# DLRM tower on one core: eleven looked-up tables, resident rows and columns, and unrolled tiles

## The chip, the cores and the metric

The kernel runs on one core of a Trainium2 chip. The metric is the device time of the whole kernel in microseconds (us). A core has five engines that work at the same time, each from its own instruction queue: TensorE (PE; its weight loads are PEld), VectorE (DVE), ScalarE (ACT), GpSimd (POOL) and SyncE (SP, which here only issues transfers). They wait for each other by semaphores. Sixteen DMA engines move data between the chip's memory and the on-chip buffers.

## The reference

26 embedding tables of 1,000 to 125,000 rows of 128 floats, a batch of 512, and three dense layers:

```python
e = jnp.stack([tbl_0[ids[:, 0]], ..., tbl_25[ids[:, 25]]], axis=1)       # 512 x 26 x 128
combined = jnp.concatenate([dense[:, None, :], e], axis=1)               # 512 x 27 x 128
interactions = jnp.einsum('bfd,bgd->bfg', combined, combined)            # 27 x 27 per sample
z = concat([dense, interactions[:, iu, ju]], axis=1)                     # 351 pairs above the diagonal
h = concat([z, dense], axis=1)                                           # 512 x 607
h = relu(h @ W_top1 + b_top1); h = relu(h @ W_top2 + b_top2)             # 512, then 256 wide
y = h @ W_top3                                                           # 512 x 1
```

## The kernel before

The batch is cut into 4 tiles of 128 samples. Two ways lead from an id to a column of `cols`, the array [128 dims, 27 features, 128 samples] that the products of pairs read.

**Looked up on TensorE** (8 tables, `LOOKED_UP`, of 8 or 10 chunks of 125 rows, 70 chunks in all), for all four tiles at once, before the first tile. SP loads the ids of the table, copied to 125 partitions (`ids_wide`, L218), and the table itself as 120 + 5 partitions (L220, L223), into a ring of `TBUF` = 4 buffers. DVE compares the ids with the row number of each chunk (`one_hot`, L554); for the last two chunks of a table ACT does it in two steps (`distance` L450, `one_hot` L461). ACT rounds the table (`table_high` L503) and DVE makes the rest (`table_low` L558). Then PE multiplies each chunk twice, high and low, 512 columns each (L303), and ACT copies the sum to `looked_up` (L439); a further ACT copy places a tile's share in `cols` (L468).

**Gathered by GpSimd** (18 tables, 72 indirect transfers of 128 rows, L278), tile by tile into one buffer `rows`, which is filled again when PE has transposed it (the wait on `group_transposed`). The gathered rows and the dense features are transposed in 6 groups of up to 4 (L324) and copied from PSUM to `cols` by ACT (L434) or DVE (L544). Some groups of the first two tiles run between the lookups.

**A tile**: `gram` (L337) makes the 27 x 27 products of each sample, 128 fp32 matmuls of two instructions each, all into one pair of banks `ps_gram`. DVE transposes the result (L568), ACT packs the pairs (L474), PE transposes them (L347), ACT copies them (L479). Layer 1 is L352 (dense part) and L357, ACT's relu L493, layer 2 L390 with the samples as rows; DVE adds the bias (L576) and does relu, the product with `w3` and the row sum in one instruction (L579). SP stores the result of a tile as 128 partitions of one float each (L209), and waits until it has landed (L211). Tile 0 is written out, tiles 1 and 2 are a hardware loop (`Fori`) on PE, ACT and DVE, and tile 3 is written out. Group transposes of the next tile lie between the layers (`WHERE_FIRST`, `WHERE`). The weights are loaded by SP behind the last table (L229 to L237); PE's first `gram` waits for `w_dense_sum` (L597).

## Time and profile before

| | us |
|---|---|
| median of 3 runs | 145.77 (144.71 to 151.08) |
| profiled execution, first to last instruction | 144.2 |
| busy: PE, DVE, ACT, POOL | 112.0, 54.9, 53.2, 79.2 |
| start of the first lookup matmul, of `gram` of tile 0, 1, 2, 3 | 12.5, 61.9, 76.5, 98.4, 120.0 |
| mean granted TensorE clock, share of full speed | 0.877 |

The times of a timeline are microseconds from the span's start. In its rows the square brackets hold the idle time of that engine ahead of the row and what ended it. Instructions of one kind in a row are merged (x8). Matmuls are pipelined: the step from one start to the next is the cost of one, not its duration.

### The profile page before, as it was taken

What the parts mean: (1) busy time and instruction counts of PE and PEld (TensorE: products, weight loads), DVE (VectorE), ACT (ScalarE), POOL (GpSimd) and SP (SyncE); (2) the same over time, 40 slices, a digit from 0 to 9 for tenths busy, and PEclk for the clock granted to TensorE, in tenths of its full rate; (3) what the DMA queues carried; (4) which work ended last, traced back from release to release, by engine and by line L of the source; (5) the groups of instructions that cost most, each with busy time, mean ns of one, the idle gap of its engine ahead of it and who ended that gap; (6) DMA issues with size and microseconds to landing.
All of it is one profiled execution on the core that took longest, in us unless ns stands there. A gap on an engine that the chain in (4) does not pass through costs nothing.

```text
span 144.2 us, 3421 instructions
## 1 busy us (share of the span) xinstructions
PE 112.0 (78%) x1430; PEld 92.8 (64%) x1434; DVE 54.9 (38%) x103; ACT 53.2 (37%) x98; POOL 79.2 (55%) x80
## 2 busy tenths in 40 slices
PE   6905948599999499789999987499559998698700
PEld 2204736488787377589899977368439997597600
DVE  4063657789479573010708440320003042040100
ACT  3053475875976749300750072210002721013200
POOL 2878778878877872058779777777775000000000
PEclk9985799789999959999999999758965999959985
DMA  2999776669599864202122275224531000000000
GB/s 51 201 218 215 178 215 178 196 186 225 150 242 238 219 191 129 57 23 59 41 57 59 41 43 47 74 71 34 51 63 55 0 0 5 0 5 5 0 0 0
DMA packets 7699, 13.76 MB, mean 95 GB/s; under 512 B 2647, under 2 KB 3927, under 8 KB 7687
## 3 DMA queue, kind: packets, MB, share of 16 engines
q1 hardware_dynamic: 5382, 8.86, 23.9%
q0 software_dynamic: 2304, 4.72, 17.1%
q8 instruction: 9, 0.15, 0.6%
q14 instruction: 4, 0.02, 0.1%
HBM read 13.58 MB, written 0.00 MB: 94 GB/s over the span
## 4 chain that ended last, share of the span: by engine, by line
PE 35%; DMA 20%; SPq 19%; issue 10%; ACT 4%; another core or an unknown queue 3%; DVE 3%; DVEq 0%; ACTq 0%
PE ps_gram L337 15%; DMA table<-in_tbl 13%; DMA w_sb<-in_w 7%; PE bank L357 6%; PE bank L390 5%; SPq L235 5%; SPq L223 4%; SPq L220 4%; PE bank L352 3%; PE ps_cols L324 3%; SPq L234 3%; PE ps_cols L390 1%; SPq L218 1%; ACT cols L434 1%
## 5 line engine op out<-in xcount | busy, mean ns | idle before, releaser
L278 POOL DMA_INDIRECT rows<-in_tbl,ids_now x72 | 78.3, 1088 | 30.6 <-issue 21.4
L303 PE MATMUL bank<-one_hot,table_high 125*128 125x512 f32 x70 | 31.2, 446 | 11.9 <-DVE table_low L558 9.7
L337 PE MATMUL ps_gram<-cols 128*27 128x27 f32 x1024 | 28.2, 291 | 6.6 <-issue 4.6
L337 PEld LDWEIGHTS ps_gram<-cols 128*27 128x27 f32 x1024 | 26.8, 212 | 8.7 <-issue 7.6
L303 PE MATMUL bank<-one_hot,table_low 125*128 125x512 f32 x70 | 30.1, 430 | 0.0
L554 DVE TENSOR_SCALAR one_hot<-ids_wide,row_of 125x512 fp32r<-125x512 int32 x54 | 22.2, 482 | 10.7 <-DMA ids_wide<-in_ids_lookup 10.6
L303 PEld LDWEIGHTS bank<-one_hot,table_high 125*128 125x128 f32 x70 | 15.0, 214 | 17.0 <-issue 13.5
L434 ACT ACTIVATE cols<-ps_cols 128x512 f32<-128x512 f32 (+1 forms) x12 | 6.1, 519 | 35.8 <-PE ps_gram L337 21.9
L568 DVE STREAM_TRANSPOSE inter<-ps_gram 128x704 f32<-128x704 f32 (+2 forms) x12 | 6.6, 599 | 29.9 <-PE ps_gram L337 29.9
L303 PEld LDWEIGHTS bank<-one_hot,table_low 125*128 125x128 f32 x70 | 15.0, 215 | 3.2
L450 ACT ACTIVATE distance<-ids_wide,row_of 125x512 f32<-125x512 int32 x16 | 10.7, 716 | 11.0 <-DMA ids_wide<-in_ids_lookup 10.9
L558 DVE TENSOR_TENSOR table_low<-table,table_high 125x1024 fp32r<-125x1024 f32 (+1 forms) x8 | 10.6, 1328 | 8.4 <-ACT table_high L503 8.4
L324 PE MATMUL ps_cols<-identity,rows 128*128 128x128 f32 x76 | 12.6, 287 | 0.8 <-issue 0.8
L357 PE MATMUL bank<-pairs,w_pairs_sb 117*128 117x128 f32 (+1 forms) x96 | 12.6, 276 | 0.4 <-ACT pairs L479 0.4
L503 ACT ACTIVATE table_high<-table 125x1024 fp32r<-125x1024 f32 (+1 forms) x8 | 9.1, 1139 | 10.2 <-DMA table<-in_tbl 10.2
L544 DVE COPY cols<-ps_cols 128x512 f32<-128x512 f32 (+1 forms) x12 | 6.6, 552 | 15.0 <-issue 7.1
L357 PEld LDWEIGHTS bank<-pairs,w_pairs_sb 117*128 117x128 f32 (+1 forms) x96 | 11.6, 191 | 0.6 <-ACT pairs L479 0.6
L324 PEld LDWEIGHTS ps_cols<-identity,rows 128*128 128x128 f32 x76 | 9.9, 150 | 3.1 <-issue 1.5
L461 ACT ACTIVATE one_hot<-distance,one 125x1024 fp32r<-125x1024 f32 x8 | 9.1, 1141 | 0.0
L390 PE MATMUL bank<-w_sb,h_cols 128*128 128x256 f32 x24 | 7.6, 471 | 2.0 <-ACT h_cols L493 2.0
L474 ACT ACTIVATE packed<-inter 128x117 f32<-128x117 f32 x12 | 4.4, 400 | 10.2 <-DVE inter L568 10.2
L288 PE MATMUL bank<-zeros 128*128 128x512 bf16 x16 | 6.6, 576 | 1.7 <-DVE ones_row L585 1.4
(41 smaller groups left out, 58.3 us busy)
## 6 DMA issues: line engine op xcount, KB each, us to landing
table<-in_tbl SPq DMA_DIRECT2D x5, 480.0 KB
ids_wide<-in_ids_lookup SPq DMA_DIRECT2D x8, 250.0 KB
table<-in_tbl SPq DMA_DIRECT2D x3, 600.0 KB
rows<-in_tbl,ids_now POOLq DMA_INDIRECT x72
w_pairs_sb<-in_w_pairs SPq DMA_DIRECT2D x1, 702.0 KB
w_dense<-in_w_dense SPq DMA_DIRECT2D x1, 512.0 KB
w_sb<-in_w SPq DMA_DIRECT2D x1, 512.0 KB
rows<-in_dense SPq DMA_DIRECT2D x4, 64.0 KB
```

The lines of the kernel that those rows point to most:

```text
L278: nc.gpsimd.indirect_dma_start(out=rows[:, f - FIRST, :], out_offset=None, in_=tables[GATHERED[n]][:, :], in_offset=bass.IndirectOffsetOnA ...
L303: last = nc.tensor.matmul(ps_lookup[i % 2][:, :], part[i % PBUF][:, c, :], one_hot[i % NBUF][:, c, :], start=c == 0 and part is table_high ...
L324: last = nc.tensor.transpose(ps_cols[g % 2][:, i, :], rows[:, f - FIRST, :], identity[:, :])
L337: last = nc.tensor.matmul(ps_gram[32 * j:32 * j + FEATS, q // (Q // 2), at:at + FEATS], cols[:, :, p], cols[:, :, p], start=True, stop=Tru ...
L357: return nc.tensor.matmul(ps_h1[n], w_pairs_sb[0:k, c, 128 * n:128 * (n + 1)], pairs[0:k, c, :], start=False, stop=c == CHUNKS - 1)
L390: last = nc.tensor.matmul(ps_h2_last if last_tile else ps_h2, h1_cols[:, n, :], w2_sb[:, n, :], start=n == 0 and not last_tile, stop=n == ...
L434: nc.scalar.activation(cols[:, GROUPS[g][0]:GROUPS[g][-1] + 1, :], ps_cols[g % 2][:, 0:len(GROUPS[g]), :], ACT.Copy).then_inc(cols_by_act, 1)
L450: nc.scalar.activation(distance[:, n, :], ids_wide[:, i, :], ACT.Square, scale=-1.0, bias=row_of[COUNTS[i]][:, first + n:first + n + 1])\
L461: nc.scalar.activation(one_hot[i % NBUF][:, COUNTS[i] - ACT_CHUNKS:COUNTS[i], :], distance[:, :, :], ACT.Relu, scale=-1.0, bias=one[:, :]) ...
L503: nc.scalar.activation(table_high[n % PBUF][:, 0:COUNTS[n], :], table[n % TBUF][:, 0:COUNTS[n], :], ACT.Copy).then_inc(high_ready, 1)
L554: nc.vector.tensor_scalar(one_hot[i % NBUF][:, n, :], ids_wide[:, i, :], row_of[c][:, n:n + 1], None, ALU.is_equal).then_inc(one_hot_by_dv ...
L558: nc.vector.tensor_tensor(table_low[i % PBUF][:, 0:c, :], table[i % TBUF][:, 0:c, :], table_high[i % PBUF][:, 0:c, :].bitcast(fp32), ALU.s ...
```

## The change

Eleven tables are worked on PE: nine (5 of 8 chunks, then 4 of 10) for all tiles, and two of 10 chunks (`LATE`) for tiles 2 and 3 alone, with 256 columns. The two are gathered for tiles 0 and 1. GpSimd's gathers become 2 x 17 + 2 x 15 = 64, and the transposed features 2 x 18 + 2 x 16 = 68 instead of 76. `rows` and `cols` hold all four tiles, so a gather waits for nothing but the ids, and a lookup's sum is copied to `cols` directly. `one_hot` is a ring of 16 chunks (before: 3 x 10), `table_low` has 2 buffers. The ids of the first two tables are loaded as one row and spread over the partitions by a matmul, and the first table comes in three parts, the second in two. The load of a table now waits for the last use of the buffer by PE. The wide ids go to 128 partitions, the tables to 112 + 13. There is no loop; PE's order is two `gram`, then layers of tiles 0 and 1, then tile by tile. Layers 2 and 3 have the samples as columns, layer 3 is on PE, and `y` is one partition, stored in two transfers. ACT and DVE wait for the weights before the second late lookup. The diff, cut to its core:

```diff
-LOOKED_UP = [3, 15, 0, 4, 5, 16, 19, 22]
...
+LOOKED_UP = [3, 15, 16, 19, 22, 0, 4, 5, 6]
+LATE = [7, 10]
+LATE_FROM = 2
+GATHERED = LATE + [n for n in range(TABLES) if n not in LOOKED_UP + LATE]
+NL, NT, NGA = len(LOOKED_UP), len(LATE), len(GATHERED)
+ON_PE = LOOKED_UP + LATE
...
+DENSE = NL + NT
+ORDER = [n + 1 for n in ON_PE] + [0] + [n + 1 for n in GATHERED[NT:]]
...
+FIRST_GROUP = NL + GROUP if NT else DENSE + GROUP
+GROUPS = [[list(range(NL if t < LATE_FROM else DENSE, FIRST_GROUP))] +
+          [list(range(f, min(f + GROUP, FEATS))) for f in range(FIRST_GROUP, FEATS, GROUP)] for t in range(TILES)]
...
 LP = 125
-LP_MAIN = 120
+LP_MAIN = 112
...
+PARTS = [[(0, 2), (2, 4), (4, c)] if i == 0 else [(0, 4), (4, c)] if i == 1 else [(0, c)]
+         for i, c in enumerate(COUNTS)]
...
+SPREAD = 2
+AT = {}
+for g_, i_ in enumerate([1, 2, 4, 5, 6]):
+    AT[0, g_] = i_
+for g_, i_ in enumerate([7, 8, "mid0", "late1", "gram1"]):
+    AT[1, g_] = i_
+for g_, i_ in enumerate(["layers0", "layers0", "layers1", "gram2", "gram2"]):
+    AT[2, g_] = i_
+for g_, i_ in enumerate(["layers2", "layers2", "gram3", "gram3", "gram3"]):
+    AT[3, g_] = i_
+SEQUENCE = [(t, g) for t in range(TILES) for g in range(NG)]
...
+            def load_ids_wide(i):
+                n = columns(i).stop - columns(i).start
+                sp.dma_start(ids_wide[i % TBUF][:, columns(i)],
+                             ids_lookup[i:i + 1, columns(i)].to_broadcast([128, n])).then_inc(ids_wide_loaded[i], 16)
+            sp.dma_start(ids_rows[:, :, :], ids_gather.rearrange("p (n t) -> p n t", t=TILES)).then_inc(ids_loaded, 16)
+            for i in range(NALL):
                 if i >= TBUF:
-                    sp.wait_ge(low_ready, i - TBUF + 1)
...
-                if i == 0:
-                    load_ids(1)
-                    load_dense(0)
+                    sp.wait_ge(one_hot_used, BEFORE[i - TBUF + 1])
+                if i >= SPREAD:
+                    load_ids_wide(i)
+                for k in range(len(PARTS[i])):
+                    if (i, k) != (0, 0):
...
+            sp.dma_start(w3_sb[:, :], w3[:, :]).then_inc(weights_loaded, 16)
+            y_out = out.rearrange("n a -> a n")
+            at = LAST * ROWS
+            sp.wait_ge(y_ready, LAST)
+            sp.dma_start(y_out[:, 0:at], y[:, 0:at]).then_inc(out_stored, 16)
+            sp.wait_ge(y_ready, TILES)
+            sp.dma_start(y_out[:, at:BATCH], y[:, at:BATCH]).then_inc(out_stored, 16)
...
+            for t in range(TILES):
+                for g, feats in enumerate(GROUPS[t]):
+                    for f in feats:
+                        if f == DENSE:
+                            continue
+                        n = gather_of(f)
+                        nc.gpsimd.indirect_dma_start(
+                            out=rows[:, n, t, :], out_offset=None, in_=tables[GATHERED[n]][:, :],
+                            in_offset=bass.IndirectOffsetOnAxis(ap=ids_rows[:, n, t:t + 1], axis=0),
+                        ).then_inc(group_gathered[t, g], 16)
...
-                last.then_inc(lookup_summed, 1)
-            def transpose_group(g, t):
-                feats = GROUPS[g]
-                if g == DENSE_GROUP:
-                    pe.wait_ge(dense_loaded, 16 * (t + 1))
-                    pe.wait_ge(group_gathered[g], 16 * (len(feats) - 1) * (t + 1))
-                else:
...
+            def gram(t, between):
+                done = NG * (t + 1)
+                pe.wait_ge(cols_by_act, (done + 1) // 2)
+                pe.wait_ge(cols_by_dve, done // 2)
+                pe.wait_ge(lookup_copied, NL if t < LATE_FROM else NALL)
+                if t >= 2:
+                    pe.wait_ge(h2_ready, K2 * (t - 1))
                 for q in range(Q):
-                    at = q % (Q // 2) * FEATS
+                    if q == HALF:
+                        between()
+                    at = q % HALF * FEATS
                     for j in range(QUADS):
                         p = Q * j + q
-                        last = nc.tensor.matmul(ps_gram[32 * j:32 * j + FEATS, q // (Q // 2), at:at + FEATS],
-                                                cols[:, :, p], cols[:, :, p], start=True, stop=True,
+                        last = nc.tensor.matmul(ps_gram[t % 2][32 * j:32 * j + FEATS, q // HALF, at:at + FEATS],
+                                                cols[:, t, :, p], cols[:, t, :, p], start=True, stop=True,
                                                 tile_position=(0, 32 * j))
                 last.then_inc(gram_ready, 1)
...
+            def layers(t, between):
+                for n in range(K1):
+                    layer1_dense(t, n, start=n % 2 == 0)
+                pe.wait_ge(inter_ready, len(TRANSPOSED) * (t + 1))
+                pe.wait_ge(packed_ready, CHUNKS * (t + 1))
+                for c in range(CHUNKS):
+                    last = transpose_pairs(t, c)
+                last.then_inc(pairs_transposed, 1)
+                between()
+                pe.wait_ge(pairs_ready, t + 1)
+                for half in range(2):
+                    for c in range(CHUNKS):
+                        for n in range(2 * half, 2 * half + 2):
+                            last = layer1(t, c, n)
+                    last.then_inc(h1_summed, 1)
+                for n in range(K1):
+                    if n % 2 == 0:
+                        pe.wait_ge(h1_ready, H1_BEFORE[t] + n // 2 + 1)
+                    if n == 0 and t > 0:
+                        pe.wait_ge(y_ready, t)
+                    for m in range(K2):
+                        last = layer2(t, n, m)
+                        if n == K1 - 1:
+                            last.then_inc(h2_summed, 1)
...
+            pe.wait_ge(zeros_ready, 1)
...
-            pe.sem_inc(group_transposed, NG)
-            for n in range(NL):
-                look_up(n)
-                for k in range(NG + AHEAD):
-                    if AFTER[k] == n:
-                        transpose_group(k % NG, k // NG)
-            pe.wait_ge(gram_pads_ready, 1)
+            for i in range(NL):
+                look_up(i)
+                transposes_at(i)
+            gram(0, lambda: transposes_at("mid0"))
+            for i in range(NL, NALL):
+                transposes_at(f"late{i - NL}")
+                look_up(i)
+            transposes_at("gram1")
+            gram(1, lambda: None)
+            transposes_at("layers0")
             pe.wait_ge(w_dense_ready, 1)
-            def transpose_at(n, t, where):
-                for g in where:
-                    if where[g] == n:
-                        transpose_group(g, t + 1)
-                        if n == 4 and g == NG - 1:
-                            keep_warm(WARM_GRAM)
-                if n == 0 and where is WHERE:
-                    keep_warm(WARM_LAYERS)
-            gram(0)
-            pe.wait_ge(lookup_copied, NL)
-            layers(0, lambda n: transpose_at(n, 0, WHERE_FIRST))
-            with pe.Fori(1, TILES - 1) as t:
-                transpose_at(-1, t, WHERE)
-                gram(t)
-                layers(t, lambda n: transpose_at(n, t, WHERE))
-            gram(TILES - 1)
-            layers(TILES - 1, lambda n: None, last_tile=True)
+            pe.wait_ge(lookup_copied, NALL)
+            layers(0, lambda: None)
+            transposes_at("layers1")
+            layers(1, lambda: layer3(0))
+            transposes_at("gram2")
+            gram(2, lambda: None)
+            transposes_at("layers2")
+            layers(2, lambda: layer3(1))
+            transposes_at("gram3")
+            gram(3, lambda: layer3(2))
+            layers_last(3)
+            layer3(3)
...
             def copy_lookup(i):
-                act.wait_ge(lookup_summed, i + 1)
-                nc.scalar.activation(looked_up[:, i, :], ps_lookup[i % 2][:, :], ACT.Copy).then_inc(lookup_copied, 1)
+                act.wait_ge(one_hot_used, BEFORE[i + 1])
+                tiles = slice(0 if i < NL else LATE_FROM, TILES)
+                nc.scalar.activation(cols[:, tiles, i, :], lookup_at(i).rearrange("p (t n) -> p t n", n=ROWS),
+                                     ACT.Copy).then_inc(lookup_copied, 1)
...
+            def copy_ids(i):
+                act.wait_ge(ids_spread, i + 2)
+                nc.scalar.activation(ids_wide[i][0:LP, :], spread_at(i), ACT.Copy).then_inc(ids_copied, 1)
...
+            act.wait_ge(weights_loaded, 6 * 16)
+            copy_groups_at("mid0")
+            for i in range(NL, NALL):
+                if i > NL:
+                    measure_distance(i)
+                    split_high(i, [0])
+                    one_hots_by_distance(i)
+                copy_groups_at(f"late{i - NL}")
+            for i in range(NL, NALL):
+                copy_lookup(i)
+            copy_groups_at("gram1")
+            pack(0)
+            copy_groups_at("layers0")
+            copy_pairs(0)
+            pack(1)
+            layer1(0)
+            copy_groups_at("layers1")
+            layer2(0)
+            copy_pairs(1)
...
+                def one_hots(a, b):
+                    for n in range(a, min(b, c - ACT_CHUNKS)):
+                        if BEFORE[i] + n >= SLOTS:
+                            dve.wait_ge(one_hot_used, BEFORE[i] + n - SLOTS + 1)
+                        if i == 0 and n < PARTS[0][0][1]:
...
+                for k, (a, b) in enumerate(PARTS[i]):
+                    one_hots(a, b)
+                    if k == 0 and i >= LOWBUF:
+                        dve.wait_ge(one_hot_used, BEFORE[i - LOWBUF + 1])
+                    dve.wait_ge(high_ready, PARTS_BEFORE[i] + k + 1)
...
+            def finish(t):
+                dve.wait_ge(y_summed, t + 1)
+                nc.vector.tensor_copy(y[:, t * ROWS:(t + 1) * ROWS], y_at(t)).then_inc(y_ready, 1)
...
+            dve.wait_ge(ids_first_loaded, 16)
+            for i in range(SPREAD):
+                nc.vector.tensor_copy(ids_float[:, i, :], ids_first[:, i * BATCH:(i + 1) * BATCH])\
+                  .then_inc(ids_float_ready, 1)
...
             dve.wait_ge(weights_loaded, 6 * 16)
             nc.vector.tensor_tensor(w_dense_sum[:, :], w_dense_2[:, 0, :], w_dense_2[:, 1, :], ALU.add)\
               .then_inc(w_dense_ready, 1)
```

## Rows read from the trace of the kernel before

**Rows 1.** Windows, all engines: busy us (count), PE clock, DMA share, GB/s

```profile
20.00:50.00 30.00, 25.43 (x110) 20.27 (x110) 22.56 (x44) 20.95 (x27) 23.69 (x21) 0.94 0.79 206
62.00:76.00 14.00, 13.93 (x311) 13.07 (x311) 3.21 (x6) 4.81 (x14) 10.71 (x11) 1.00 0.19 50
```

**Rows 2.** Timeline of PE: start, us, the lookups

```profile
12.50 0.76 PE L303 MATMUL bank<-one_hot,table_high 125*128 125x512 f32 x1 [5.49 <-DVE table_low L558]
21.32 0.40 PE L303 MATMUL bank<-one_hot,table_high 125*128 125x512 f32 x1
21.56 0.39 PE L303 MATMUL bank<-one_hot,table_low 125*128 125x512 f32 x1
```

**Rows 3.** Timeline of ACT and DVE while lookups run

```profile
33.32 1.34 ACT L450 ACTIVATE distance<-ids_wide,row_of 125x512 f32<-125x512 int32 x2
36.02 1.27 ACT L503 ACTIVATE table_high<-table 125x1280 fp32r<-125x1280 f32 x1 [1.36 <-DMA table<-in_tbl]
37.67 0.59 ACT L439 ACTIVATE looked_up<-bank 128x512 f32<-128x512 f32 x1
38.15 1.15 ACT L461 ACTIVATE one_hot<-distance,one 125x1024 fp32r<-125x1024 f32 x1
...
32.95 3.26 DVE L554 TENSOR_SCALAR one_hot<-ids_wide,row_of 125x512 fp32r<-125x512 int32 x8 [0.20 <-DMA ids_wide<-in_ids_lookup]
37.32 1.49 DVE L558 TENSOR_TENSOR table_low<-table,table_high 125x1280 fp32r<-125x1280 f32 x1 [1.12 <-ACT table_high L503]
43.89 0.68 DVE L544 COPY cols<-ps_cols 128x512 f32<-128x512 f32 x1
```

**Rows 4.** Waits by engine and releaser: total us, times, longest

```profile
ACT distance L450 <- DMA ids_wide<-in_ids_lookup: 10.9, 7, 4.4
```

**Rows 5.** Timeline of SP's queue: first issue, and that of one table

```profile
0.74 0.38 SPq L201 DMA_DIRECT2D ids_now<-in_ids_gather  x1
...
13.63 5.33 SPq L220 DMA_DIRECT2D table<-in_tbl  x1
```

**Rows 6.** Timeline of PE: gram of tiles 0 to 3

```profile
61.88 6.46 PE L337 MATMUL ps_gram<-cols 128*27 128x27 f32 x256 [1.42 <-DVE w_dense_sum L597]
75.94 0.60 PE L324 MATMUL ps_cols<-identity,rows 128*128 128x128 f32 x4
76.47 6.44 PE L337 MATMUL ps_gram<-cols 128*27 128x27 f32 x256
98.42 4.02 PE L337 MATMUL ps_gram<-cols 128*27 128x27 f32 x154
119.95 3.91 PE L337 MATMUL ps_gram<-cols 128*27 128x27 f32 x154 [0.43 <-DVE cols L544]
```

**Rows 7.** Waits of SP: total us, times, longest

```profile
SPq L211 <- DMA out_y<-y: 29.1, 4, 7.9
```

**Rows 8.** Timeline: the first store, and three idle stretches behind stores

```profile
81.06 0.35 SPq L209 DMA_DIRECT2D out_y<-y  x1
92.04 0.96 ACT L493 ACTIVATE h_cols<-bank 128x128 f32<-128x128 f32 x4 [4.63 <-remote]
...
97.11 39.89 SPq L209 DMA_DIRECT2D out_y<-y  x3
...
103.82 0.21 PE L337 MATMUL ps_gram<-cols 128*27 128x27 f32 x1 [1.38 <-issue]
...
125.25 2.89 PE L337 MATMUL ps_gram<-cols 128*27 128x27 f32 x102 [1.39 <-issue]
```

**Rows 9.** Timeline of POOL: the first gather, released by its ids

```profile
3.58 1.10 POOL L278 DMA_INDIRECT rows<-in_tbl,ids_now  x1 [1.90 <-issue]
```

**Rows 10.** Timeline of DVE: the last tile

```profile
128.17 1.65 DVE L568 STREAM_TRANSPOSE inter<-ps_gram 128x704 f32<-128x704 f32 x3 [8.28 <-PE ps_gram L337]
136.21 0.42 DVE L579 SCALAR_TENSOR_TENSOR h_w<-ps_cols,w_sb 128x256 f32<-128x256 f32 x1 [6.39 <-PE ps_cols L390]
```

**Rows 11.** Groups by line and form, GpSimd's gathers

```profile
L278 POOL DMA_INDIRECT rows<-in_tbl,ids_now x72 | 78.3, 1088 | 30.6 <-issue 21.4 <-DMA ids_now<-in_ids_gather 4.8 <-PE ps_cols L324 4.4
```

More of the change, by code:

```diff
@@ L194, in inter_pairs, with by_act, copies_before, load_table_part @@
                            [list(inter_at.ap[0]), [33, CHUNK_F], [32, SHIFTS]])
+        def by_act(s):
+            return s % 2 == 0
+        def copies_before(s):
+            return s // 2
+        H1_BEFORE = [2 * t for t in range(TILES)]
+        PAIRS_BEFORE = list(range(TILES))
+        def load_table_part(queue, i, k):
+            c = COUNTS[i]
+            a, b = PARTS[i][k]
+            main = tables[ON_PE[i]][0:c * LP_MAIN, :].rearrange("(p c) d -> p c d", c=c)
+            rest = tables[ON_PE[i]][c * LP_MAIN:, :].rearrange("(p c) d -> p c d", c=c)
+            queue.dma_start(table[i % TBUF][0:LP_MAIN, a:b, :], main[:, a:b, :]).then_inc(table_loaded[i][k], 16)
+            queue.dma_start(table[i % TBUF][LP_MAIN:LP, a:b, :], rest[:, a:b, :]).then_inc(table_loaded[i][k], 16)
         block = ctx.enter_context(nc.Block())
@@ L294, in look_up @@
-                pe.wait_ge(low_ready, i + 1)
-                if i >= 2:
-                    pe.wait_ge(lookup_copied, i - 1)
-                for c in range(COUNTS[i]):
-                    if c < COUNTS[i] - ACT_CHUNKS:
-                        pe.wait_ge(one_hot_by_dve, sum(COUNTS[:i]) - i * ACT_CHUNKS + c + 1)
-                    else:
-                        pe.wait_ge(one_hots_by_act, i + 1)
-                    for part in (table_high, table_low):
-                        last = nc.tensor.matmul(ps_lookup[i % 2][:, :], part[i % PBUF][:, c, :],
-                                                one_hot[i % NBUF][:, c, :],
-                                                start=c == 0 and part is table_high,
-                                                stop=c == COUNTS[i] - 1 and part is table_low)
@@ new lines, in copy_pairs, with layer1 @@
+            def copy_pairs(t):
+                act.wait_ge(pairs_transposed, t + 1)
+                nc.scalar.activation(
+                    pairs[0:CHUNK, :, :],
+                    ps_gram[t % 2][0:CHUNK, 0, 0:CHUNKS * ROWS].rearrange("p (c n) -> p c n", n=ROWS),
+                    ACT.Copy).then_inc(pairs_ready, 1)
+            def layer1(t):
+                if t > 0:
+                    act.wait_ge(h2_summed, K2 * t)
+                for half in range(2):
+                    act.wait_ge(h1_summed, H1_BEFORE[t] + half + 1)
+                    nc.scalar.activation(h1_cols[:, 2 * half:2 * half + 2, :], ps_h1[half][:, 0:2, :],
+                                         ACT.Relu).then_inc(h1_ready, 1)
@@ new lines, in _ @@
+            act.dma_start(ids_first, ids_lookup[0:SPREAD, :].rearrange("(a t) n -> a (t n)", a=1))\
+               .then_inc(ids_first_loaded, 16)
+            load_table_part(act, 0, 0)
+            split_high(0, [0])
+            copy_ids(0)
+            split_high(0, [1])
+            copy_ids(1)
+            split_high(0, [2])
+            measure_distance(0)
+            one_hots_by_distance(0)
+            for n in range(1, NL + 2):
+                if n < NALL and n <= NL:
+                    measure_distance(n)
+                    split_high(n, range(len(PARTS[n])))
+                if n >= 2:
+                    copy_groups_at(n - 2)
```

555 lines of the change are left out of this document (273 added, 282 removed).

## The prediction

> **What bounds the kernel now.** I read the windows first. Two stretches look alike on PE and are not. While the lookups run (20 to 50 us) PE is busy 25.4 of 30 us, the DMA engines carry 206 GB/s at a mean share of 0.79, and DVE and ACT are busy 22.6 and 21.0 us. In the steady part of tile 0 (62 to 76 us) PE is busy 13.93 of 14 us at full clock, DMA is at 0.19 and DVE and ACT have slack [rows 1]. So stage one is fed by transfers and preparation, stage two is PE alone.
>
> The timeline of PE gives the marks of stage one: first lookup matmul at 12.50 us and a step of 0.24 us between two [rows 2]; the stage ends with the first `gram` at 61.88 [rows 6]. The 140 matmuls are 33.6 us of work in a stretch of 49. The waits say what is late: ACT alone waits 10.9 us for wide ids [rows 4], and SP is held 5.33 us in the issue of one table because its queue is full [rows 5].
>
> In stage two tile 0 takes 76.47 - 61.88 = 14.59 us from `gram` to `gram`, tile 1 takes 21.95, tile 2 21.53 [rows 6]: the same work, 14.3 us lost in two tiles. The stalls follow the stores. SP waits 29.1 us for four stores of 128 single floats, 7.3 us each [rows 7]. The first is issued at 81.06, and ACT stands 4.63 us up to 92.04; behind the next two (the row that begins at 97.11 merges the last three; the second of them follows tile 2, at 119.7) PE stands inside `gram` in pieces from 102.4 to 106.6, of which the first is 1.38 us, and once for 1.39 us, with "issue" as the reason [rows 8], which is no semaphore of the program. While a store is on its way, something that the engines need from memory comes late; I take this to be their instructions. The last store's 7.6 us (from 136.21 + 0.42 [rows 10] to the span's end at 144.2) are the kernel's tail.
>
> **The change part by part.**
>
> *Head.* POOL's first gather starts at 3.58, right after its ids landed [rows 9]; the small row of first ids should land as early. Then five short steps of about 0.45 us each (ids to float, spread, compare, high part, low part): first lookup at about 6. Table 0 ends later, through ACT's queue: five pieces of high parts and id copies (2.4 us), distance 1.34, one-hot 1.15 [rows 3], so 3.6 + 1.3 + 4.9 = 9.8 us. Bounds: 8 to 12.5 (nothing gained).
>
> *Nine tables.* Per table ACT issues distance 1.34, high 1.18 for 10 chunks (1.0 for 8), lookup copy 0.48, one-hot 1.15 [rows 3]: 4.0 us for 8 chunks, 4.15 for 10, and 0.48 for a group now and then. DVE: 0.41 a comparison (3.26 for 8), low 1.49, so 4.75 for 10 chunks and below 4 for 8, and 0.68 per group copy [rows 3]. PE: 3.8 and 4.8, and 0.53 per group of four transposes [rows 2, 6]. So with data there ACT paces the 8-chunk tables and DVE and PE the 10-chunk ones. Table 8 is prepared at 9.8 + 4 x 4.05 + 4 x 4.75 + 2 x 0.68 = 46.4; lookup 4.6, copies 1.0: `gram` of tile 0 at 52.0, against 61.88 with one table less. The 16-slot ring lets DVE run over a table ahead, and the load's later release (last use by PE, not `table_low`) still leaves three tables in flight, so I cost both at nothing; without that cover they cost up to 0.5 us a table.
>
> Is the data there? Up to table 8: 5.12 MB of tables, 1.84 of wide ids, 0.26 dense = 7.2 MB, beside gathers of 64 KB every 1.28 us (51 GB/s). At 206 GB/s this takes 7.2 / 0.155 = 46.6 us, too slow; at full share, 206 / 0.79 = 261 GB/s [rows 1], it takes 34 us. Before, a fifth of the engines' time was idle while SP's queue was full [rows 5], which means that some engines were full and others not. The new partition counts (128, 112 + 13 for 125, 120 + 5) can even this out, and I take 261.
>
> The Trainium skill, page "DMA: Bandwidth & Descriptors", section "Why a DMA increments its semaphore by 16 and not by 1", says that a transfer runs on the largest number of engines up to 16 that divides its slowest dimension. By that the wide ids went over 5 engines and the tables over 15, and now go over 16. An estimate from it for a 10-chunk table: the fullest engine carried 50 + 40 + 5 = 95 KB and now some 56, so the pace of the loads would fall by two fifths; the trace's 0.79 with a full queue fits, but no row here shows single engines.
>
> *Late tables.* 40 matmuls of 256 columns. The trace has 512 columns at 0.24 us and 128 x 128 transposes at 0.13 [rows 2, 6]; I take half of 0.24, since a weight load fits into 0.13: 4.8 us (9.6 if the columns save nothing). Second late table: ACT and DVE wait for the weights first, and behind that wait stand its comparisons, high and low parts, and the copies of tile 1's groups. Late tables, ids and weights are 3.3 MB, 15.5 us at 210 GB/s net behind table 8: in by about 54. PE comes to it at 52 + 6.4 + 0.5 + 2.4 + 0.5 = 61.8; DVE's rest (sum 0.7, copy 0.7, comparisons, low 1.5) is done then. No wait.
>
> *Tiles.* Gram 0 to end of gram 3 is three tiles and a gram: 3 x 14.59 + 6.4 = 50.2. Transposes: 42 instead of 57 in it, -2.0. Late lookups +4.8. What the group transposes hid between the layers is now exposed: one copy of all pairs (0.65, three times), in tile 2 DVE's 1.65 us and the packing behind gram less the dense matmuls (1.2), and group copies ahead of grams 1 to 3 (2.5 in all): +5.7. Layer 2 has the same work the other way round (16 of 128 columns for 8 of 256), three layer-3 products are +0.5. The stalls (14.3) go with three of the stores. Sum 59.2: gram 3 ends at 111.2. The two `gram` in a row with double banks hide DVE's transposes and packing of tiles 0 and 1; without that, +2.
>
> *End.* From the end of gram 3, at 128.1, to 136.21 layers 1 and 2 of the last tile took 8.1 us [rows 10]. Two relus, layer 3 and a small copy replace 0.42 us of DVE: 9.4. `y` is ready at 120.6. Its store is one run of 512 bytes. Between 7.6 (single floats) and 2.8 (issue of the first ids at 0.74 to their use at 3.58 [rows 5, 9]) I take 2.5 to 2.8: a single run is near the latter. The span ends at 123.2.
>
> The same page, section "Specifications", says that pieces under 512 B are read, modified and written back; by it the old stores paid this 128 times and the new last one not at all, and the sum would be as it stands; no row here shows a store of another size.
>
> The profiled span is 144.2, the median 145.77, so 1.5 lies around it: **124.5 us**. Gathers: 64 x (1.09 + 0.30) + 3.6 + 2 = 95 us for the last to land [rows 11], needed at about 103.
>
> **The rivals.**
> - *A, as above*: 124.5; its own range 117 to 131 (head +-2, late columns +4.8, exposed waits +-3).
> - *B, transfers keep 206 GB/s.* For it: the rate is all that a row shows. Table 8 lands at 48, gram 0 starts at 57 (+5); weights land at 69, the second late table is ready at 74 against 67 (+7): 137.
> - *C, the stalls are not the stores'* but come from gathers, which run until 85 to 95 also after. For it: two of three stalls fall beside gathers. Against: tile 0 has gathers and none, tile 3 has none and stalls. One tile's loss, 7.4: 132.
> - *D, slower: fetching straight code.* If the stalls belong to code that is new to PE, all of it is new now: one of up to 4.6 us for each gram and each tile's layers, eight are +37: 161. It decides from five stalls on (23 us against the gain of 21). Against: grams of tiles 0 and 1 run unbroken (x256) on first-met code [rows 6].
> - *E, the change doesn't feed PE*: gathers slow to 1.65 us each beside denser DVE work, the last lands at 111 instead of 95 and tile 3 waits 8: 132.
>
> **How the numbers follow.** A 0.67, B 0.12, C 0.10, D 0.06, E 0.05. The range has A's low end, and reaches up to B: 117 to 137; outside lie D and tails of A and B, 0.15 to 0.2. Faster by over 2% (about what a measurement of this kernel can tell from no change) needs under 142.9: A, B, C, E but for a tail, 0.92; slower 0.05, same 0.03.
>
> **What would show it.** Right: first lookup near 6, gram of tile 0 near 52, no idle time over 1 us within grams, DMA share and rate both up in the lookups, last store landed within 3 us. Wrong: ACT still waiting some 10 us for wide ids (B); "issue" gaps in grams beside gathers (C) or after them (D); waits of PE for `rows` (E); PE waiting for `table_low` of the second late table (the weights' gate).

## The result, and the profile after

| | before | after |
|---|---|---|
| median, us | 147.61 (144.71 to 151.08) | 126.87 (126.78 to 127.83) |
| profiled execution, first to last instruction | 144.2 | 124.9 |
| busy: PE, DVE, ACT, POOL | 112.0, 54.9, 53.2, 79.2 | 109.6, 68.9, 65.8, 81.1 |
| first lookup matmul | 12.5 | 6.8 |
| start of `gram` of tile 0, 1, 2, 3 | 61.9, 76.5, 98.4, 120.0 | 53.2, 68.8, 90.8, 108.0 |
| mean granted TensorE clock | 0.877 | 1.000 |

The time falls to 0.875 of before, with an interval of 0.866 to 0.884. I forecast 124.5, between 117 and 137. Some executions of each kernel are over 1.5% longer than its fastest: ratios and intervals leave them out (two of the four of before, so that 0.875 is 127.1 over 145.2), and so do the differences called "like for like" below, while the medians keep them.

The windows of the kernel after, in the two stretches of [rows 1] (columns as there):

```profile
20.00:50.00 30.00, 27.82 (x130) 22.43 (x129) 28.56 (x56) 26.40 (x35) 25.12 (x17) 1.00 0.99 234
62.00:76.00 14.00, 12.88 (x310) 12.40 (x310) 10.50 (x13) 4.65 (x8) 11.58 (x8) 1.00 0.14 36
```

While the lookups run, the DMA engines are now busy all the time (0.99 against 0.79), and DVE is busy 28.6 of 30 us. Stage one is full on three sides at once: transfers, DVE and PE.

The timeline of PE, the lines that answer to [rows 2] and [rows 6]:

```profile
6.76 0.47 PE L362 MATMUL ps_gram<-one_hot,table_high 125*128 125x512 f32 x1 [0.61 <-DVE table_low L696]
...
53.24 3.36 PE L399 MATMUL ps_gram<-cols 128*27 128x27 f32 x128 [1.27 <-ACT cols L525]
57.11 0.66 PE L377 MATMUL ps_cols<-identity,rows 128*128 128x128 f32 x4 [0.51 <-DMA rows<-in_tbl,ids_rows]
57.70 0.39 PE L399 MATMUL ps_gram<-cols 128*27 128x27 f32 x7
58.63 3.14 PE L399 MATMUL ps_gram<-cols 128*27 128x27 f32 x121 [0.54 <-issue]
61.70 0.38 PE L362 MATMUL ps_h<-one_hot,table_high 125*128 125x256 f32 x1
61.93 0.28 PE L364 MATMUL ps_h<-one_hot,table_low 125*128 125x256 f32 x1
...
65.37 0.36 PE L362 MATMUL ps_h<-one_hot,table_high 125*128 125x256 f32 x1 [0.56 <-issue]
...
68.78 6.41 PE L399 MATMUL ps_gram<-cols 128*27 128x27 f32 x256 [0.56 <-issue]
...
90.77 6.47 PE L399 MATMUL ps_gram<-cols 128*27 128x27 f32 x256 [0.61 <-ACT cols L519]
...
108.00 3.21 PE L399 MATMUL ps_gram<-cols 128*27 128x27 f32 x125 [0.56 <-issue]
```

The grams of tiles 1 and 2 run unbroken (x256); that of tile 3 is cut only by the four small matmuls of `layer3`. The pauses of [rows 8], over 1 us within a gram, are gone.

The waits, the lines that answer to [rows 4] and [rows 7], with DVE's for the weights:

```profile
DVE w_dense L731 <- DMA w_sb<-in_w: 7.5, 1, 7.5
...
ACT table_high L565 <- DMA table<-in_tbl: 3.0, 5, 1.1
...
SPq L116 <- DMA out_y<-y: 0.8, 1, 0.8
```

ACT's 10.9 us for wide ids have no successor, and SP's 29.1 us for stores have shrunk to 0.8.

The span lost 19.3 us: 8.6 up to the first gram (61.88 to 53.24, with one table more in it), 4.8 from there to the end of gram 3 (66.2 to 61.5, with two late tables in it), and 6.1 in the tail behind the ready `y` (7.6 to 1.5); the last tile's layers cost 0.2 more (8.5 to 8.7).

### The profile page after: what moved, and what is told of

Its sections match the earlier page's. It is cut to its first block, busy times and chain, and to the rows that moved or that the text cites. A ratio compares the mean times of both kernels' runs of the same rounds, so it can differ in the third digit from the quotient of the medians.

```text
span 124.9 us, 3601 instructions
## 1 busy us (share of the span) xinstructions
PE 109.6 (88%) x1525; PEld 93.5 (75%) x1525; DVE 68.9 (55%) x125; ACT 65.8 (53%) x107; POOL 81.1 (65%) x72
## 4 chain that ended last, share of the span: by engine, by line
PE 44%; POOL 31%; issue 10%; DMA 8%; DVE 3%; ACT 3%; ACTq 0%
POOL rows L333 31%; PE ps_gram L399 18%; PE ps_h L413 8%; DMA rows<-in_tbl,ids_rows 6%; PE ps_gram L417 6%; PE ps_cols L377 3%; DVE inter L707 3%; PE ps_h L362 2%; PE ps_h L364 2%; DMA ids_rows<-in_ids_gather 2%; PE ps_h L408 1%; ACT pairs L578 1%; PE ps_gram L405 1%; PE ps_gram L413 1%; ACT packed L573 1%
## 5 line engine op out<-in xcount | busy, mean ns | idle before, releaser
L333 POOL DMA_INDIRECT rows<-in_tbl,ids_rows x64 | 80.3, 1254 | 20.4 <-issue 19.2
L362 PE MATMUL ps_gram<-one_hot,table_high 125*128 125x512 f32 x80 | 32.1, 401 | 4.5 <-DVE table_low L696 2.7
L364 PE MATMUL ps_gram<-one_hot,table_low 125*128 125x512 f32 x80 | 31.2, 391 | 0.0
L399 PE MATMUL ps_gram<-cols 128*27 128x27 f32 x1024 | 26.5, 292 | 3.5 <-issue 1.7
L688 DVE TENSOR_SCALAR one_hot<-ids_wide,row_of 125x512 fp32r<-125x512 int32 (+1 forms) x76 | 29.6, 463 | 0.0
L362 PEld LDWEIGHTS ps_gram<-one_hot,table_high 125*128 125x128 f32 x80 | 15.0, 188 | 9.8 <-issue 5.7
L540 ACT ACTIVATE distance<-ids_wide,row_of 125x512 f32<-125x512 int32 (+1 forms) x22 | 15.1, 736 | 5.7 <-issue 4.8
L565 ACT ACTIVATE table_high<-table 125x1280 fp32r<-125x1280 f32 (+3 forms) x14 | 15.9, 1145 | 3.3 <-DMA table<-in_tbl 3.0
L364 PEld LDWEIGHTS ps_gram<-one_hot,table_low 125*128 125x128 f32 x80 | 15.0, 188 | 2.8
L696 DVE TENSOR_TENSOR table_low<-table,table_high 125x1280 fp32r<-125x1280 f32 (+3 forms) x14 | 15.5, 1110 | 2.8 <-ACT table_high L565 2.0
L552 ACT ACTIVATE one_hot<-distance,one 125x1024 fp32r<-125x1024 f32 (+1 forms) x11 | 11.8, 1068 | 1.4 <-PE ps_gram L364 0.9
```

What stands on the lines that cost most here:

```text
L333: nc.gpsimd.indirect_dma_start(out=rows[:, n, t, :], out_offset=None, in_=tables[GATHERED[n]][:, :], in_offset=bass.IndirectOffsetOnAxis(a ...
L362: nc.tensor.matmul(lookup_at(i), table_high[i % HBUF][:, c, :], hot, start=c == 0, stop=False)
L364: nc.tensor.matmul(lookup_at(i), table_low[i % LOWBUF][:, c, :], hot, start=False, stop=c == COUNTS[i] - 1).then_inc(one_hot_used, 1)
L399: last = nc.tensor.matmul(ps_gram[t % 2][32 * j:32 * j + FEATS, q // HALF, at:at + FEATS], cols[:, t, :, p], cols[:, t, :, p], start=True, ...
L540: nc.scalar.activation(distance[:, n, 0:n_cols], ids_wide[i % TBUF][0:LP, columns(i)], ACT.Square, scale=-1.0, bias=row_of[COUNTS[i]][:, f ...
L565: nc.scalar.activation(table_high[i % HBUF][:, a:b, :], table[i % TBUF][:, a:b, :], ACT.Copy).then_inc(high_ready, 1)
```

## The experiments

Each kernel was timed in three rounds, with the kernel before beside it on the same chip. The medians of before were 151.6, 150.85 and 148.05 us in the three groups (runs 1 to 4, 5 to 8, 9 to 12), so what is compared stands in one group wherever it could. Below, S stands for "the stores make the stalls", L for "the loop makes them", K for "the partition counts set the rate of the transfers", P for "the gathers bound it", and M for "what PE reads with gaps slows the other engines".

### 1 and 2: are the stalls the stores' or the loop's?

Run 1 is the kernel before without the stores of tiles 0 to 2; `y` of these tiles is not written:

```diff
-                    store(t - 1)
+                    sp.wait_ge(y_ready, t)
+                    sp.sem_inc(y_free, 1)
```

> The kernel before with one edit: the stores of tiles 0, 1 and 2 are left out (those rows of the output are not written); the last tile's store stays. Theory S (the store of 128 single floats, while it is under way, holds up instruction fetch): the three stalls go, tiles 1 and 2 take about 14.6 us instead of 22 each, the clock dips behind them go too, and the time falls by 12 to 16 us, to about 132. Rival L (the stalls come from the hardware loop, whose code is fetched anew): no change, within 1 us. Rival G (they come from GpSimd's gathers): no change either.

Run 2 is the kernel before with its three `Fori` (PE, ACT, DVE) and POOL's written out:

```diff
-            with pe.Fori(1, TILES - 1) as t:
+            for t in range(1, TILES - 1):
```

> The kernel before with its hardware loops on PE, ACT, DVE and GpSimd written out, nothing else. Theory S: the stalls stay, since the four stores stay; time within 2% of before, tiles 1 and 2 near 22 us. Rival L (refetch of the loop's code): both stalls go, 10 to 14 us less. If new code itself stalls PE (rival D of the prediction): slower by 2 us or more.

Measured: 138.59 (137.12 to 139.86) and 153.18 (150.52 to 154.55) against 151.6; like for like, 138.1 and 150.5 against the one run of 146.31. The timeline of PE in run 2, gram of tile 2:

```profile
94.84 3.36 PE L337 MATMUL ps_gram<-cols 128*27 128x27 f32 x126
102.83 0.21 PE L337 MATMUL ps_gram<-cols 128*27 128x27 f32 x1 [4.62 <-issue]
104.92 0.21 PE L337 MATMUL ps_gram<-cols 128*27 128x27 f32 x1 [1.88 <-issue]
106.16 0.21 PE L337 MATMUL ps_gram<-cols 128*27 128x27 f32 x1 [1.04 <-issue]
107.41 0.21 PE L337 MATMUL ps_gram<-cols 128*27 128x27 f32 x1 [1.04 <-issue]
```

The store of tile 1 was issued at 94.46 in this run. Without a loop the pauses are still there (12.1 us within grams in this execution, against 4.6 in that of before); without the stores all four grams ran unbroken (x256, from 61.52, 76.37, 94.75 and 114.63). S holds for the pauses, and L falls, and so does a cause in the gathers, which all remained in run 1. Run 2 is slower than before by 1.6 us (medians) or 4.2 (like for like, one run each), so a small cost of code without a loop is not excluded.

S does not hold in its size. Stores left out gain 8.2 us like for like, 6.9 by the spans of the two profiled executions (137.3 against 144.2), and 13.0 only by the medians. Tiles 1 and 2 take 18.4 and 19.9 us, not the 14.6 that I had expected. PE's timeline of run 1:

```profile
94.17 0.65 PE L325 MATMUL ps_cols<-identity,rows 128*128 128x128 f32 x4 [2.30 <-DMA rows<-in_tbl,ids_now]
94.75 6.45 PE L338 MATMUL ps_gram<-cols 128*27 128x27 f32 x256
109.51 0.65 PE L325 MATMUL ps_cols<-identity,rows 128*128 128x128 f32 x4 [2.16 <-DMA rows<-in_tbl,ids_now]
110.00 3.44 PE L391 MATMUL bank<-w_sb,h_cols 128*128 128x256 f32 x8
```

The last gather starts at 110.62, against 109.69 in the kernel before: with the pauses gone PE now waits 4.5 us for gathered rows, and behind the second wait layer 2 takes 3.44 us instead of 1.89, with a mean granted clock of 0.91 in tile 2. The pauses had hidden this.

Run 2 also bears on the Trainium skill, page "Runtime: NRT & Kernel Launch", section "Instruction fetch mechanics", which says that a taken branch can break the prefetch and that kernels prefer full unrolling: here unrolling gained nothing.

### 3: the small stores put back into the kernel after

Each tile's `y` is laid out as 128 single floats with gaps and stored when it is ready; SP waits until it has landed, as before.

```diff
-        y = sb("y", [1, BATCH])
+        y = sb("y", [1, 2, ROWS, 2])
...
+            for t in range(TILES):
+                sp.wait_ge(y_ready, t + 1)
+                sp.dma_start(y_out[:, t * ROWS:(t + 1) * ROWS], y[:, t % 2, :, 0], ...)
+                sp.wait_ge(out_stored, 16 * (t + 1))
```

> The changed kernel with one edit: y is stored after each tile as 128 pieces of one float, from a source with a step of two floats, as four stores with a wait for each. Theory S: the last store takes 7 us instead of 1.4 (tail +5 to +6) and the other three bring back stalls of 1 to 5 us each, in the layers or gram 4 to 8 us behind a store: 136 to 146. Rival L: only the tail comes back, +6 us, 132 to 133. If the size of the pieces has nothing to do with it: within 1 us of the changed kernel.

Measured: 135.47 (133.06 to 139.25), 8.6 over the 126.87 of the kernel after (6.6 like for like); just under the range. Its PE timeline, gram of tiles 0, 1 and 2:

```profile
59.99 3.15 PE L397 MATMUL ps_gram<-cols 128*27 128x27 f32 x121 [2.51 <-issue]
...
71.23 6.39 PE L397 MATMUL ps_gram<-cols 128*27 128x27 f32 x256 [0.56 <-issue]
...
93.20 5.70 PE L397 MATMUL ps_gram<-cols 128*27 128x27 f32 x215 [0.61 <-ACT cols L517]
100.11 1.22 PE L397 MATMUL ps_gram<-cols 128*27 128x27 f32 x41 [1.21 <-issue]
```

The profiled execution is 9.8 us longer than that of the kernel after (134.7 against 124.9). The tail makes 5.4 of it (6.9 us from `y` at 127.80 to the end, against 1.5). Another 2.45 are there before any store (gram 1 at 71.23 against 68.78), and what is left for the three stores in the middle is 1.9, some 0.6 each. A pause of 1.21 us falls in gram 2, 11 us behind the issue of the first store (87.49); whether it is that store's is open. So a store costs here what I expected in the tail, and under 1 us instead of several in the middle. The 2.51 us in gram 0 have no store near them, so stores are not the only cause of "issue": the last transfers of tables and weights are landing then (DMA share 0.70 from 56 to 60).

### 4, 5 and 6: the partition counts

Run 4 is the kernel before with the counts of the change, run 6 the kernel after with the old ones, run 5 the kernel after once more.

```diff
-LP_MAIN = 120
+LP_MAIN = 112
-        ids_wide = sb("ids_wide", [LP, NL, BATCH], i32)
+        ids_wide = sb("ids_wide", [128, NL, BATCH], i32)
```

> The kernel before with the new partition counts alone: tables as 112 + 13 partitions instead of 120 + 5, wide ids on 128 instead of 125. Theory K (uneven spreading over the DMA engines held the loads back): DMA share in the lookups rises from 0.79 towards 1 and the rate from 206 towards 230 to 260 GB/s, gram of tile 0 starts 3 to 8 us earlier and the time falls by as much. Rival: the rate was bound elsewhere (by memory or by the size of pieces): the share and rate stay, within 1 us of before.

> The changed kernel unedited, as the measure for the three runs beside it on this chip: 126.5 to 128.

> The changed kernel with the partition counts of before: tables as 120 + 5, wide ids on 125. Theory K (the counts set the pace of the loads): the rate in the lookups falls to about 205 GB/s, gram of tile 0 starts near 60 instead of 53, the weights and with them the second late table come late: 10 to 14 us slower, rival B's 137. If the counts matter only beside the order of before: under 2 us.

Measured: run 4 141.73 (136.81 to 143.31) against 151.6, 9.9 less (9.5 like for like); run 5 127.4 (125.11 to 128.09); run 6 140.34 (135.99 to 143.66), 12.9 more than run 5 (11.9 like for like). The windows of run 4:

```profile
15.00:40.00 25.00, 25.00 (x120) 20.69 (x120) 24.23 (x47) 23.32 (x31) 20.43 (x16) 1.00 1.04 252
```

the same stretch of the kernel before:

```profile
15.00:40.00 25.00, 20.50 (x84) 16.10 (x84) 18.46 (x36) 17.29 (x22) 19.82 (x18) 0.90 0.71 190
```

and of run 6, to be held against the 0.99 and 234 GB/s of the kernel after:

```profile
20.00:50.00 30.00, 25.40 (x97) 19.93 (x96) 23.69 (x46) 22.34 (x29) 23.91 (x21) 0.83 0.72 188
```

Both ways the counts alone move the share of busy engines between about 0.7 and 1.0, and PE's granted clock moved with it (0.90 to 1.00, and 1.00 to 0.83): with the old counts PE ran part of the time at the lower of its two levels (1.2 GHz). The clock does not follow the share alone: in run 9 below it is 0.92 from 15 to 40 us at a share of 1.04. Run 4 starts gram 0 at 47.93, 13.9 us before [rows 6], where I expected 3 to 8. Run 9 has the same counts and starts it at 51.60, 10.3 us before, so single executions differ here by some 4 us. By the rule of the Trainium skill that the prediction weighed ("DMA: Bandwidth & Descriptors", "Why a DMA increments its semaphore by 16 and not by 1"), the counts decide on how many engines a transfer runs; the traces agree, with 0.71 to 1.04. Of run 4's 13.9 us some 4 are given back later: PE waits 1.50 and 0.77 for gathered rows ahead of the grams of tiles 1 and 2, and the stores still make pauses in three grams, of which the longest is

```profile
113.87 0.36 PE L337 MATMUL ps_gram<-cols 128*27 128x27 f32 x2 [3.19 <-issue]
```

### 9: both cures on the kernel before

> The kernel before with two edits together: the new partition counts, and the stores of tiles 0 to 2 left out (those rows of the output are not written). Stage one ends near 48 us as with the counts alone. If stalls and loads are all that matters: 48 + 4 x 14.6 + 12 + 8, near 124, level with the changed kernel. Theory P (72 gathers of 1.3 to 1.5 us, each waiting for its row buffer): the last gather ends at 105 to 112 whatever PE does, PE waits for rows in tiles 1 and 2 (4.5 us with the stores alone left out), and the time is 130 to 135.

Measured: 131.39 (130.44 to 133.55), ratio 0.891 (0.880 to 0.902), where stalls and loads alone would have given 124. Like for like the two gain 9.5 and 8.2 us separately, 17.7 in sum, and 16.1 together (147.2 to 131.1). The waits of this run name what keeps it from 124:

```profile
PE ps_cols L325 <- DMA rows<-in_tbl,ids_now: 10.1, 8, 4.3
```

The last of 72 gathers is issued at 104.36, and all four grams are unbroken. P holds: with data and stores cured, PE of the old kernel waits 10.1 us for gathered rows. Two edits of a few lines thus bring the time to 0.891 of before, where the whole change brings it to 0.875 (0.842 by the one run of the second group): they are between seven and nine tenths of its gain. What remains, some 3 to 6 us, is all that resident rows, eleven tables, the spread ids, the new order and the 6 us of tail bring together; no run takes these apart but for the late tables and the spread ids below.

### 7, 12 and 11: none, ten and three late tables

Run 7 drops the late tables (nine for all tiles, 68 gathers), run 12 makes ten for all tiles and none late (64 gathers), run 11 has eight and three late (66 gathers).

```diff
-LATE = [7, 10]
+LATE = []
-for g_, i_ in enumerate([7, 8, "mid0", "late1", "gram1"]):
+for g_, i_ in enumerate([7, 8, "mid0", "gram1", "gram1"]):
```

Run 12 has `7` behind the nine of `LOOKED_UP` besides.

> The changed kernel without the two late tables: they are gathered for all tiles (68 gathers instead of 64), and their transposes join tiles 2 and 3. PE alone: 4.8 us of late lookups go, 0.5 us of transposes and some waits come: 122 to 124. Theory P (GpSimd's gathers, 1.55 us each, end at 102.7 and are needed at 106): four more end at 109, tile 3's last group is needed 4 us earlier than now, so PE waits 5 to 6 us and it comes out even, 126 to 129.

> No late table, but ten tables for all tiles instead of nine (64 gathers). Against the run without late tables (122.8): stage one + 4.8 us, transposes - 0.5, and by theory P PE's 2 us of waiting for rows go: 124.5 to 126. If the gathers are not what PE waits for: 127.

> The changed kernel with 8 tables for all tiles and 3 late ones (66 gathers). Stage one has 4.8 us less for DVE, stage two 2.4 us more for PE and one more preparation by ACT and DVE. PE alone: 2 us less than the changed kernel, 125. Theory P: the gathers end 2 to 3 us later and are needed 2 us earlier, so nothing is gained or 1 us lost: 126 to 129.

Measured: run 7 122.78 (122.06 to 123.64), 4.6 below the 127.4 of run 5 in its group (2.3 like for like, against the one run of 125.11), and 0.828 (0.813 to 0.842) of before; run 12 122.70 (122.27 to 125.74), 0.833 (0.823 to 0.843); run 11 128.63 (127.09 to 129.86), 0.871 (0.858 to 0.883). Run 7 beats the kernel after: its four runs lie below all eight of that kernel (125.11 to 128.09). So does run 12 but for one run of 125.74. The waits of run 7:

```profile
POOL rows L333 <- issue: 20.4, 67, 0.3
DVE w_dense L731 <- DMA w_sb<-in_w: 3.2, 1, 3.2
...
PE ps_cols L377 <- DMA rows<-in_tbl,ids_rows: 2.0, 2, 1.7
```

Four gathers more cost PE 2.0 us of waiting, less than the 4.8 us of late matmuls and the work around them. The mean gather is shorter without the late tables: POOL's group in run 7 and in the kernel after,

```profile
L333 POOL DMA_INDIRECT rows<-in_tbl,ids_rows x68 | 78.6, 1155 | 21.6 <-issue 20.4 <-DMA ids_rows<-in_ids_gather 1.2
```

```profile
L333 POOL DMA_INDIRECT rows<-in_tbl,ids_rows x64 | 80.3, 1254 | 20.4 <-issue 19.2 <-DMA ids_rows<-in_ids_gather 1.2
```

so 68 gathers end at 101.8 and 64 at 102.4. That DVE's work for the late tables slows the gathers fits, but is not shown: run 11, with one late table more and one table less before gram 0, has a mean of 1138 ns. Run 11 gives a third point: its last gather ends at 97.7, yet it is no faster than the kernel after. Gram 0 starts at 46.40, but then DVE stands for the weights,

```profile
58.87 0.69 DVE L739 TENSOR_TENSOR w_dense<-w_dense 128x512 f32<-128x512 f32 x1 [10.06 <-DMA w_sb<-in_w]
```

and the late tables' comparisons stand behind that. PE then waits for their low parts: 2.49 us up to 63.56, at the second late table (its `table_low` ended at 63.46), and 1.46 us up to 68.08, at the third. Another 2.73 us within gram 0 are "issue". The time I had right, the reason not: I had expected it from the gathers.

### 8: the first ids without the matmul

All ids come as wide copies, the first two tables' too.

```diff
-SPREAD = 2
+SPREAD = 0
```

> The changed kernel with the ids of the first two tables loaded wide like the others, not spread by a matmul (ten warming matmuls instead of six and four). The first wide ids land at 5 to 7 us beside the tables, before they landed at 7.4: first lookup at 8 to 9 instead of 6.8. If DVE's full queue from 5 to 50 us sets the pace, all of it moves by that: 1 to 2.5 us slower, 128 to 129.5; if the pace is set later by DMA: no change.

Measured: 128.04 (127.46 to 130.05) against 127.4 (125.11 to 128.09), which these runs cannot tell apart; like for like it is 127.9 against the one run of 125.11, so a loss of up to 2.7 us is not excluded. The way that I had expected it did not show: the first lookup starts at 6.93 instead of 6.76, not at 8 to 9. Over 128 partitions the wide ids come early enough on their own, and no gain of the spread by a matmul is shown.

### 10: does the gram slow its neighbours?

In the kernel after, DVE's transposes of tile 0, which lie beside the gram of tile 1, last 6.9 us instead of 1.65. The gram reads 27 floats that lie 512 bytes apart. Run 10 reads 27 neighbouring floats, so its products are not the reference's; everything else is as it was.

```diff
-  cols[:, t, :, p], cols[:, t, :, p], start=True
+  flat[:, FEATS * p:FEATS * (p + 1)], flat[:, FEATS * p:FEATS * (p + 1)], start=True
```

> The changed kernel whose gram reads 27 neighbouring floats for each sample instead of 27 floats with a step of 128 (the products are then not those of the reference; the number of instructions is the same). Theory M (PE's strided reads hold up the other engines on the same memory): DVE's three transposes of tile 0 beside gram of tile 1 take 1.65 us instead of 6.9, and ACT's rounding of a table beside gram of tile 0 1.3 instead of 3.8; the time falls by 0 to 1 us, since most of this is hidden. Rival (PE's many small writes to PSUM do it): they stay at 3 to 7 us.

Measured: 122.91 (121.13 to 124.95), 0.825 (0.812 to 0.838) of before. DVE's timeline in the kernel after, beside the gram and alone:

```profile
68.59 6.89 DVE L707 STREAM_TRANSPOSE inter<-ps_gram 128x704 f32<-128x704 f32 x3
76.33 1.65 DVE L707 STREAM_TRANSPOSE inter<-ps_gram 128x704 f32<-128x704 f32 x3 [0.84 <-ACT packed L573]
```

and in run 10, beside the gram:

```profile
68.14 1.63 DVE L708 STREAM_TRANSPOSE inter<-ps_gram 128x704 f32<-128x704 f32 x3
```

The gram of tile 1 starts at 68.33 in run 10 and writes its results faster than before, so it is the gaps in what PE reads that slow DVE, not PE's activity or its writes. ACT's `table_high` beside gram 0 goes from 3.80 to 1.26 with it; the kernel after first, then run 10:

```profile
58.82 3.80 ACT L565 ACTIVATE table_high<-table 125x1280 fp32r<-125x1280 f32 x1
```

```profile
56.11 1.26 ACT L566 ACTIVATE table_high<-table 125x1280 fp32r<-125x1280 f32 x1
```

M holds. The time fell by some 4 us and not by the 0 to 1 that I had expected (121.4 like for like, against 125.1 in run 5 and 127.1 in the result), since the gram itself halves. Groups by line and form of run 10, and then of the kernel after:

```profile
L400 PE MATMUL ps_gram<-cols 128*27 128x27 f32 x1024 | 14.0, 202 | 8.1 <-issue 5.6 <-ACT cols L526 1.3 <-ACT cols L520 0.6
L400 PEld LDWEIGHTS ps_gram<-cols 128*27 128x27 f32 x1024 | 12.0, 113 | 11.0 <-issue 7.4 <-ACT cols L520 3.2
```

```profile
L399 PE MATMUL ps_gram<-cols 128*27 128x27 f32 x1024 | 26.5, 292 | 3.5 <-issue 1.7
L399 PEld LDWEIGHTS ps_gram<-cols 128*27 128x27 f32 x1024 | 25.9, 211 | 4.7 <-ACT cols L519 3.1
```

26.5 us of gram become 14.0, and 3.9 of the 12.5 come back as "issue" (1.7 to 5.6). The Trainium skill, page "SBUF — State Buffer", section "Door 1: The DMA port swizzle", says that each access to a new 16-byte line of the buffer pays a penalty, and that full rate needs at least two hits a line; the 113 ns against 211 ns agree. Section "Who interferes with whom" of the same page of the Trainium skill says that PE and ACT wait for no one; the 3.80 us of ACT speak against it, and the measurement decides.

## Why the prediction was right, point by point

*Head.* First lookup forecast at about 6, measured 6.76; bound only loosely to the new ids (run 8).

*Nine tables.* Gram 0 at 52.0, measured 53.24 (55.25 in run 5, the same kernel). The pace of the preparation was right, the data were a closer call than I wrote. The full-share rate was mis-sized: I scaled 206 GB/s by 0.79 to 261, and the kernel after moves 234 at a share of 0.99. At 234 the 7.2 MB take 7.2 / (0.234 - 0.051) = 39 us, still inside the 46 of preparation, so nothing followed for gram 0; it followed for the weights. They landed at 57.9 instead of 54, DVE stood 7.5 us for them, and PE came to the second late table at 65.37 instead of 61.8, when DVE's `table_low` had just ended (65.27); 0.56 us of PE's time hang on it, the rest is what had come late before it. Run 11 shows the same gate with 10.06 us of DVE's waiting.

*The counts' worth.* I treated them as what makes the ninth table possible, and rival B as 12.5 us slower than A (137 against 124.5). Run 6 is that rival made real: 12.9 us slower than run 5 (11.9 like for like). Its parts differ: gram 0 comes 8.6 us later than in the kernel after (61.80 against 53.24), where the rival had 5, and the rest is less than its 7. The size was right, and so was the weight of the rule that the prediction set beside the trace.

*Late tables.* 40 matmuls of 256 columns at half the step: forecast 0.12 us each, measured 0.12 (61.93 to 62.04). What the sum missed is that this 4.8 us is not repaid: run 7 leaves them out and is 2.3 to 4.6 us faster.

*Tiles.* Gram 0 to the end of gram 3: 59.2 forecast, 61.5 measured. Of the 2.3 lost, 1.6 are in gram 0 (8.5 us instead of 6.9: PE waited 0.51 for gathered rows and 0.54 for "issue"), and the second late table's 0.56 comes on top. The exposed waits were about as in the sum: 0.58 for the pairs, 0.90 for the packing of tile 2, 0.44 to 0.61 ahead of the grams. That two grams in a row hide DVE's transposes held with less margin than the sum had: 6.89 us for 1.65, which ended at 75.5, and PE had the dense matmuls to do until 76.7.

*The stalls.* "The stalls (14.3) go with three of the stores": they went (x256), and run 1 confirms the stores as the cause of the pauses on the kernel before. Rival C, gathers, falls with it as their cause, since all gathers remained. The size was partly luck. In the two tiles that the 14.3 were read from, run 1 gives back 5.2 us (43.5 to 38.3); 9.1 stay, of them 4.5 as waits for gathered rows and 1.6 in one layer 2 at the lower clock. So the 14.3 were not the stores' alone: the order of before would have kept most of them, and it took the new kernel, where a gather waits for nothing but its ids, to lose them all. Which of its edits did that no run separates. Rival D, a pause of up to 4.6 us for each gram and each tile's layers on new code, falls with the kernel after itself, whose straight code has no pause over 1 us within a gram; run 2 leaves room for a small cost. Run 3 limits the stores' part: in the new kernel a small store costs under 1 us in the middle, and pauses for "issue" of 2.5 us also come without any store. What the engines lack then is not shown in any row; that it is their instructions stays my reading.

*The end.* 9.4 forecast, 8.7 measured; the last store 2.5 to 2.8 forecast, 1.5 measured. The error of the tail (1.1) offsets half of the 2.3.

*Gathers.* Their price was mis-sized: 1.25 us instead of 1.09, so the last landed at about 104, some 9 us after the forecast 95, where `gram` of tile 3 needed it at about 106. Rival E (gathers at 1.65, PE waits 8) didn't happen, and its margin had shrunk to some 2 us. Earlier there was none: in the middle of gram 0 PE waits 0.51 us for rows whose transfer took 7.6 us from issue to landing beside the last loads, and in run 5 it waits 2.7 us just ahead of gram 0. The sum had no such wait.

*The sum.* +1.2 (first gram) + 2.3 (tiles) - 0.7 (last layers) - 1.1 (tail) = +1.7 on the span of 123.2, and 0.4 more around it. The last 0.2 is a slip in my addition (123.2 + 1.5 is 124.7): 124.5 became 126.87.

## What to carry to other kernels

Count the partitions of every load before restructuring a kernel around its transfers, and look for result stores of single elements: two edits of a few lines gave most of the gain here (a ratio of 0.891, where the whole change has 0.875). Time lost behind a pause is not all the pause's: take it away and see what was waiting behind it (here the gathers). After a large rewrite, take its parts out again one by one: the two late tables cost 2.3 to 4.6 us, and no gain of the matmul that spreads the ids was shown. The gram, whose operands lie 512 bytes apart in the buffer, cost twice here: its own rate, and that of the engines beside it.

## What the runs showed of the hardware

- A store of 128 single floats is waited for 5.9 us (run 3) to 7.3 us (mean of before). In the old kernel engines that have no part in it stand for up to 4.6 us at once behind it, which without the stores they don't (run 1). One run of 512 bytes was waited for 0.8 us.
- PE's reads of 27 floats 512 bytes apart slow DVE's transposes beside them from 1.65 to 6.89 us and ACT's rounding of a table from 1.26 to 3.80, and PE's own weight loads from 113 to 211 ns.
- Some gathers are slow while DVE compares and rounds. POOL's timeline of the kernel after, the longest of them:

```profile
61.26 4.84 POOL L333 DMA_INDIRECT rows<-in_tbl,ids_rows  x1 [0.30 <-issue]
```

DVE's comparisons and `table_low` run from 61.63 to 65.27 then, and a gather beside an idle DVE takes 0.94: this one seems to wait for nearly the whole block, since it ends at 66.10, 0.83 behind it. Not every gather does: from 20 to 50 us, with DVE busy 28.6 of 30, 17 gathers took 1.48 on average and one at 24.13 took 0.94. The Trainium skill, page "SBUF — State Buffer", section "Who interferes with whom", says that DVE and GpSimd share a pair of ports, and that one can hold it for a whole instruction while the other blocks. That fits; I ran no experiment on it alone.
